# A routed feed-forward on one core: a third up bank, products and copies further behind, and stores as 1 KB rows

## The chip, the core and the metric

The kernel runs on one core of a Trainium2 chip. The metric is the device time of one execution in microseconds. TensorE (PE in the profile) does the matrix products, VectorE (DVE) and ScalarE (ACT) the element-wise work, GpSimd (POOL) the scatters and gathers, and SyncE (SP) issues the other DMAs.

## What is computed

The reference is one block with two routed feed-forward layers around an attention, over 32 sequences of 256 tokens of width 128.

```python
def ffn(x):                      # x: 8192 tokens x 128
    logits = x @ gate_w.T + expert_bias          # 12 experts, 8 real, 4 "zero"
    topk_logits, topk_idx = top_k(logits, 2)
    topk_w = softmax(topk_logits)
    h = silu(einsum('btd,efd->btef', x, w1))     # 256 hidden
    y = einsum('btef,edf->bted', h, w2)
    return sum_of_chosen(topk_w * y) + w_zero * x

x = x + 0.5 * ffn(layernorm(x))
x = x + attention(layernorm(x))  # 16 heads of 8, a banded prior on the scores
x = x + 0.5 * ffn(layernorm(x))
```

## The kernel before

**Segments and groups.** The tokens of both feed-forward layers are cut into ten segments, 0 to 9: four of 8 tiles of 128 tokens (0, 1, 8, 9) and six of 16 tiles (2 to 7). Segments 0 to 4 are the first layer, 5 to 9 the second. For each segment the kernel routes the tokens, scatters each token to two slots sorted by expert in a DRAM buffer (`xg`), and runs an expert stage over groups of 256 slots (`GS`): 15 groups in a short segment, 23 in a long one. Every group belongs to one expert. The results go to a second DRAM buffer (`yg`), from which GpSimd gathers each token's two rows, and VectorE adds them to the token (`combine`). Expert stages of segments 2 to 7 stand between turns of the attention loop (`PHASES`), so attention's TensorE work waits until a stage has ended (`banks_back`, L527), and the stage begins only after the previous turn (`banks_left`, L519).

**One group, g.** Each engine runs its own list, in order, and counts on semaphores.

- SP: `load_cols` (L329) issues a transposing DMA of 128 KB into one of `RX` = 6 buffers `x_cols`, once the up products of group g-6 are done; `store_y` (L336) stores a finished group. The loop (L353) issues load g and then store g - `AHEAD`, with `AHEAD` = 9; at step `AHEAD` + 3 it also issues six DMAs that bring the operands of the next attention turn (`operand_rows`, L370). Six loads are issued ahead of the stage.
- TensorE: `up` (L463) makes two halves of the hidden values, 256 columns each, in one PSUM bank of `U` = (0, 1); six products, high and low bf16 parts. `down` (L477) makes two tiles of 128 slots in a bank of `Y` = (2, 3); twelve products. In step g it does up products g, then down products g - 2, then whatever the plan of the next segment's routing asks for: `turn` (transposes of tokens, L422), `gate` (logits, L431), `ranks` (L435), in the order of L507 to L513.
- ScalarE: `silu` (L772) reads the up bank twice, as f32 into `h_f` (three buffers) and as bf16 into `h_hi` (four). `take_y` (L780) copies the down bank into one of `RY` = 4 buffers `y_rows`, once the store of group g - 4 has landed. In step g it does silu g, in some segments a `zero` expert tile, then copy g - 2.
- VectorE: `low_part` (L1219) subtracts, giving `h_lo`. In step g it does low part g and then the step's share of the next segment's routing (statistics, normalisation, first and second choice, weights, expert bases, slots). The plan (L95) fixes the step of each.

So TensorE's down products of a group wait for VectorE's low part and for the copy of the group two before; up products wait for the silu of the group two before, as there are two up banks.

**The rows of a result.** Down products of tile j cover slots j x 128 to j x 128 + 127 of the group; partition p of `y_rows` holds slot p and slot 128 + p. The store writes two separate rows of 512 bytes for each partition.

**Attention's banks.** `M` = (6, 7): banks 6 and 7 hold attention's transposed tokens, projections and outputs. Bank 7 is also `TF`, where the routing transposes its tokens. Batch 0's tokens and projections are made inside segment 1's stage, in bank 6.

Of the kernel before, what the change touches and what calls it, by code (L numbers as in the profile page):

```python
# [20 lines left out]
P = 128  # L21
# [22 lines left out]
def build(nc, x, wq, bq, wk, bk, wv, bv, wo, bo, lam, gate, ebias, w1, w2, ident, tri, prior, out, reach):  # L44
# [79 lines left out]
    with ExitStack() as ctx:  # L124
# [168 lines left out]
        def _(sp):  # L293
# [42 lines left out]
            def store_y(q, g):  # L336
                n = G0[q] + g
                if g == 0 and q >= 2:
                    used = max((i for i in range(q) if groups[i] == groups[q] and i % 2 == q % 2), default=-1)
                    wait(sp, combined, T0[used + 1])  # L340
                wait(sp, C["y_ready"], n + 1)
                rows = yg[q][g * GS:(g + 1) * GS, :]
                sp.dma_start(rows.rearrange("(j p) d -> p j d", p=P), y_rows[:, n % RY]).then_inc(y_out[n % RY], 16)

# [5 lines left out]
            out_tiles = out.rearrange("(n p) d -> p n d", p=P)  # L350
            AHEAD = RX + 3

# [56 lines left out]

        U, Y, GR, TF = (0, 1), (2, 3), 4, 7  # L410
        ST, MX, PV, M = (0, 1), (2, 3, 4), 5, (6, 7)
        RK = 256

        @block.tensor
        def _(pe):
# [47 lines left out]
            def up(q, g, e):  # L463
                n = G0[q] + g
                pe.wait_ge(cols_in[n % RX], 16 * (n // RX + 1))
                wait(pe, C["hi_ready"], n - 1)
                hi, lo = x_cols[:, n % RX, 0, :], x_cols[:, n % RX, 1, :]
                for c in range(2):
                    o = banks[:, U[n % 2], bass.ts(c, GS)]
                    w_hi = w_all[:, bass.ds(e + c * P, P)]  # L470
                    w_lo = w_all[:, bass.ds(e + 256 + c * P, P)]
                    pe.matmul(o, w_hi, hi, start=True, stop=False)  # L472
                    pe.matmul(o, w_hi, lo, start=False, stop=False)  # L473
                    mm = pe.matmul(o, w_lo, hi, start=False, stop=True)  # L474
                mm.then_inc(C["up_done"], 1)
# [17 lines left out]
            def experts(q, nxt=None):  # L493
# [3 lines left out]
                pe.wait_ge(R["owners_ready"], q + 1)  # L497
                for g in range(ng + 2):
                    if g == 0:
# [3 lines left out]
                    if g % 8 == 7 and g + 1 < ng:  # L503
                        held.update(zip(range(g + 1, g + 9), load_owners(q, g + 1)))
                    if 2 <= g < ng + 2:
                        down(q, g - 2, held.pop(g - 2))
                    for what, i in at.get(g, ()):  # L507
# [19 lines left out]
            def banks_back(q, nxt=None):  # L527

                pe.wait_ge(C["hi_ready"], G0[q + 1])
                pe.wait_ge(C["y_ready"], G0[q + 1])  # L530
                if nxt:
                    pe.wait_ge(R["xtf_ready"], K0[nxt + 1])
                    pe.wait_ge(R["ranks_read"], nxt + 1)
# [4 lines left out]
            def turn_tokens_of(b):  # L538
# [4 lines left out]
                for t in range(KT):  # L543
                    mm = pe.transpose(banks[:, M[0], bass.ts(t, P)], a_xn[:, t, :], ident_f[:])
                mm.then_inc(A["xn_turned"], 1)

            def project(b):

                wait(pe, A["xt_ready"], b + 1)
                for which, w_hi, w_lo in ((0, wq_hi, wq_lo), (1, wk_hi, wk_lo)):  # L550
                    o = banks[:, M[0], bass.ts(which, L)]
                    pe.matmul(o, w_hi[:], a_xt_hi[:], start=True, stop=False)
# [194 lines left out]
        def _(act):  # L747
# [18 lines left out]
            def add_zero_expert(q, t):  # L766
# [3 lines left out]
                               scale=z_scale[:, q % 2, t:t + 1]).then_inc(R["zero_added"], 1)  # L770

            def silu(q, g):  # L772
                n = G0[q] + g
                wait(act, C["up_done"], n + 1)
                wait(act, C["lo_ready"], n - 2)
                act.activation(h_f[:, n % 3, :], banks[:, U[n % 2], :], ACT.Silu)  # L776
                wait(act, C["down_done"], n - 3)
                act.activation(h_hi[:, n % 4, :], banks[:, U[n % 2], :], ACT.Silu).then_inc(C["hi_ready"], 1)  # L778

# [7 lines left out]
            def experts(q, nxt=None, zero=()):  # L787
                ng = groups[q]
                at = plan(nxt)
                for g in range(ng + 2):  # L790
                    if g < ng:
                        silu(q, g)
                    if 4 <= g:
                        for i in zero[g - 4:g - 3]:
                            add_zero_expert(*i)
                    if 2 <= g < ng + 2:
                        take_y(q, g - 2)
                    for what, i in at.get(g, ()):
# [18 lines left out]
            def token_cols_of(b):  # L817

                wait(act, A["xn_turned"], b + 1)
                wait(act, A["v_done"], b)  # L820
                act.activation(a_xt_hi[:], banks[:, M[0], 0:L], ACT.Copy).then_inc(A["xt_hi_ready"], 1)

            def high_part(b):
# [3 lines left out]
                for which in range(2):  # L827
                    i = act.activation(kq_hi[:, which, :], banks[:, M[0], bass.ts(which, L)], ACT.Identity,
                                       bias=bias_col[:, which:which + 1])
# [233 lines left out]
        def _(dve):  # L1063
# [287 lines left out]
            def token_low(b):  # L1351

                wait(dve, A["xt_hi_ready"], b + 1)
                dve.tensor_tensor(a_xt_lo[:], banks[:, M[0], 0:L], a_xt_hi[:], ALU.subtract).then_inc(A["xt_ready"], 1)

            def low_part_of(b):

                wait(dve, A["kq_hi_ready"], b + 1)
                for which in range(2):
                    i = dve.scalar_tensor_tensor(kq_lo[:, which, :], banks[:, M[0], bass.ts(which, L)],  # L1360
                                                 bias_col[:, which:which + 1], kq_hi[:, which, :], ALU.add, ALU.subtract)
# [121 lines left out]
```

## Time and profile before

| | us |
|---|---|
| median of 3 runs | 1200.27 (1199.32 to 1204.29) |
| the profiled execution | 1204.33 |
| its span | 1202.4 |
| TensorE busy | 918.0 (76%) |
| VectorE busy | 902.6 (75%) |
| ScalarE busy | 717.6 (60%) |
| GpSimd busy | 627.3 (52%) |

The span is the time from the first to the last instruction of the program on the core; the execution takes 1.9 us more. Busy shares are averages over stages of different kinds: the ten expert stages take some 415 us of the span together, and the rest is attention, routing and the two ends. In this text a stage is named by its segment. Matrix products overlap, so TensorE's busy time and the mean of one product say less than the distance from one group's start to the next.

### The profile page before, as it was taken

The page shows a single profiled execution, that of the slowest core. Times are in us where ns is not written, and L with a number is a line of the kernel's source. Part 1 is how long each engine was busy: PE and PEld are TensorE (multiplying, and loading weights), DVE is VectorE, ACT ScalarE, POOL GpSimd, SP SyncE. Part 2 cuts the span into 40 slices and gives each one's busy share as a digit, 9 for nine tenths or more (in the row PEclk, how much of TensorE's full clock was granted, in tenths as well). Part 3 has the DMA queues.
Part 4 walks back from the last instruction along what each step waited for, and adds up shares of the span by engine and source line. Part 5 has one row for each costly group of instructions (what it writes and reads, how often), then busy time and mean ns, then how long its engine had stood idle before and what let it go on. Part 6 is the DMA issues. An engine that isn't in the chain of part 4 may idle for free.

```text
span 1202.4 us, 37493 instructions
## 1 busy us (share of the span) xinstructions
PE 918.0 (76%) x13558; PEld 622.6 (52%) x13558; DVE 902.6 (75%) x2405; ACT 717.6 (60%) x1486; POOL 627.3 (52%) x697
## 2 busy tenths in 40 slices
PE   2278588888868888788888878889888888785770
PEld 1257344575557454574444754545664456443660
DVE  5558778787866888877888779888868876775634
ACT  2177445668656756678556676656677466742760
POOL 1576357504765544445443555455545536763745
PEclk9998679899988999899989999999999899997895
DMA  8366266353247211462112651112551158341574
GB/s 255 81 147 119 81 196 190 89 124 92 75 93 157 74 51 55 102 149 75 50 54 64 131 128 59 52 59 73 116 139 55 59 112 173 97 92 36 144 155 114
DMA packets 248881, 125.30 MB, mean 104 GB/s; under 512 B 124384, under 2 KB 238925, under 8 KB 248448
## 3 DMA queue, kind: packets, MB, share of 16 engines
q1 hardware_dynamic: 232320, 94.01, 30.9%
q0 software_dynamic: 16384, 28.89, 10.6%
q8 instruction: 116, 1.90, 0.7%
q14 instruction: 61, 0.50, 0.1%
HBM read 36.25 MB, written 65.31 MB: 84 GB/s over the span
## 4 chain that ended last, share of the span: by engine, by line
PE 42%; DVE 29%; issue 14%; ACT 6%; DMA 3%; POOL 3%; SPq 1%; DVEq 0%; POOLq 0%; ACTq 0%
DVE row_max L1327 8%; PE banks L594 7%; PE banks L623 7%; PE banks L569 4%; DVE h_lo L1223 3%; PE banks L431 2%; PE banks L472 2%; PE banks L487 2%; PE banks L474 2%; PE banks L473 2%; PE banks L489 2%; PE banks L689 2%; PE banks L490 2%; DMA yg<-y_rows 2%; PE banks L635 2%
## 5 line engine op out<-in xcount | busy, mean ns | idle before, releaser
L849 ACT ACTIVATE probs<-banks 128x512 f32<-128x512 f32 x512 | 278.2, 596 | 206.3 <-PE banks L594 202.3
L1327 DVE TENSOR_REDUCE row_max<-banks 128x2 f32<-128x512 f32 x512 | 328.9, 685 | 62.5 <-PE banks L594 60.8
L938 POOL DMA_INDIRECT big<-yg,slots x256 | 256.8, 1003 | 217.4 <-ACT y_rows L784 67.0
L924 POOL DMA_INDIRECT xg<-xs,slots x256 | 256.5, 1002 | 198.3 <-PE banks L594 118.8
L1223 DVE TENSOR_TENSOR h_lo<-h_f,h_hi 128x512 bf16<-128x512 f32 x198 | 134.0, 688 | 124.6 <-ACT h_hi L778 119.3
L623 PE MATMUL banks<-probs,v_op 128*32 128x256 f32 x2048 | 191.1, 397 | 3.5 <-ACT ot_sb L837 1.7
L594 PE MATMUL banks<-band_parts,thirds 96*32 96x296 bf16 (+2 forms) x4096 | 182.1, 286 | 0.0
L487 PE MATMUL banks<-w_all,h_hi 128*128 x792 | 152.6, 224 | 34.4 <-DVE h_lo L1223 20.6
L776 ACT ACTIVATE h_f<-banks 128x512 f32<-128x512 f32 x198 | 119.7, 605 | 95.7 <-PE banks L474 93.4
L569 PE MATMUL banks<-q_op,k_op 32*128 32x256 bf16 x1024 | 122.8, 283 | 51.8 <-issue 43.8
L472 PE MATMUL banks<-x_cols,w_all 128*128 128x256 bf16 x396 | 116.1, 293 | 44.4 <-DMA x_cols<-xg 14.3
L489 PE MATMUL banks<-w_all,h_hi 128*128 x792 | 148.3, 224 | 0.0
L490 PE MATMUL banks<-w_all,h_lo 128*128 x792 | 147.4, 223 | 0.0
L594 PEld LDWEIGHTS banks<-band_parts,thirds 96*32 96x32 bf16 x4096 | 99.6, 98 | 60.4 <-issue 60.4
L561 PE MATMUL banks<-k_op,q_in 32*128 32x256 bf16 x1024 | 124.7, 287 | 7.7 <-DVE row_max L1327 5.2
L778 ACT ACTIVATE h_hi<-banks 128x512 bf16<-128x512 f32 x198 | 119.5, 604 | 0.0
L473 PE MATMUL banks<-x_cols,w_all 128*128 128x256 bf16 x396 | 116.4, 294 | 0.0
L474 PE MATMUL banks<-x_cols,w_all 128*128 128x256 bf16 x396 | 116.2, 293 | 0.0
L784 ACT ACTIVATE y_rows<-banks 128x256 f32<-128x256 f32 x198 | 78.6, 397 | 53.2 <-DMA yg<-y_rows 30.3
L487 PEld LDWEIGHTS banks<-w_all,h_hi 128*128 128x128 bf16 x792 | 79.4, 100 | 52.9 <-issue 48.5
L569 PEld LDWEIGHTS banks<-q_op,k_op 32*128 32x128 bf16 x1024 | 42.0, 92 | 121.0 <-issue 106.2
L623 PEld LDWEIGHTS banks<-probs,v_op 128*32 128x32 f32 x2048 | 82.1, 114 | 13.9 <-issue 9.3
(173 smaller groups left out, 1629.5 us busy)
## 6 DMA issues: line engine op xcount, KB each, us to landing
yg<-y_rows SPq DMA_DIRECT2D x198, 128.0 KB
k_op<-kq_kept SPq DMA_DIRECT2D x96, 64.0 KB
q_in<-kq_kept SPq DMA_DIRECT2D x96, 64.0 KB
xg<-zeros SPq DMA_DIRECT2D x2, 2944.0 KB
xg<-xs,slots POOLq DMA_INDIRECT x256
big<-yg,slots POOLq DMA_INDIRECT x256, 2.7
kq_kept<-kq_hi SPq DMA_DIRECT2D x32, 128.0 KB
kq_kept<-kq_lo SPq DMA_DIRECT2D x32, 128.0 KB
```

The source lines that it names most:

```text
L473: pe.matmul(o, w_hi, lo, start=False, stop=False)
L487: pe.matmul(o, h_hi[:, n % 4, cols], w_hi, start=c == 0 and j == 0, stop=False, skip_group_check=True)
L489: pe.matmul(o, h_hi[:, n % 4, cols], w_lo, start=False, stop=False, skip_group_check=True)
L490: mm = pe.matmul(o, h_lo[:, n % 4, cols], w_hi, start=False, stop=c == 1, skip_group_check=True)
L569: return pe.matmul(banks[:, ST[u % 2], bass.ts(k, L)], k_op[r:r + 32, par, g, bass.ts(kt, P)], q_op[r:r + 32, g, :], start=k == 0, stop=Tr ...
L594: return pe.matmul(banks[32 * r:32 * r + 32, bank, :].rearrange("p (k c) -> p k c", k=2)[:, :, c0:c1], thirds[:], bc(band_parts[:, first:f ...
L623: mm = pe.matmul(banks[32 * j:32 * j + 32, PV, bass.ts(k, L)], v_op[:, par, kt, J * (2 * gp + k) + j, :], probs[:, w // 2 % 2, j, bass.ts( ...
L849: act.activation(probs[:, q % 2, u % 4, :], banks[:, ST[u % 2], :], ACT.Exp).then_inc(A["exp_done"], 1)
L924: pool.indirect_dma_start(xg[q], bass.IndirectOffsetOnAxis(slots[:, q % 4, c, t:t + 1], 0), xs[:, q % 2, t, :], None, bounds_check=groups[ ...
L938: pool.indirect_dma_start(y_back[:, i, c, :], None, yg[q], bass.IndirectOffsetOnAxis(slots[:, q % 4, c, t:t + 1], 0)).then_inc(gathered[i] ...
L1223: dve.tensor_tensor(h_lo[:, n % 4, :], h_f[:, n % 3, :], h_hi[:, n % 4, :], ALU.subtract).then_inc(C["lo_ready"], 1)
L1327: dve.tensor_reduce(row_max[:, gp, :, qt, j], banks[:, MX[(16 * b + v) % 3], :].rearrange("p (k c) -> p k c", k=2), AX.X, ALU.max).then_in ...
```

## The change

Four things change.

- Three up banks: `U` = (0, 1, 6), and up products wait for the silu of the group three before. As bank 6 is now used in every expert stage, batch 0's attention tokens and projections, which are made inside segment 1's stage, move to bank 7 (`cols_bank`), and the end of that stage also waits until they are read.
- Down products come three groups behind up products (`BEHIND` = 3), copies four groups behind silus.
- `AHEAD` is 11, so a store is issued after the load eleven groups further on, and `operand_rows` at step 14 instead of 12.
- The store writes, for each partition, one row of 1 KB, which is two neighbouring slots. For that, partition p must hold slots 2p and 2p + 1: the two silus read the up bank with a stride of two elements (`by_parity`) and write even slots ahead of odd ones, and the down products are as before.

```diff
@@ SP
-                sp.dma_start(rows.rearrange("(j p) d -> p j d", p=P), y_rows[:, n % RY]).then_inc(y_out[n % RY], 16)
+                sp.dma_start(rows.rearrange("(p j) d -> p (j d)", p=P),
+                             y_rows[:, n % RY].rearrange("p j d -> p (j d)")).then_inc(y_out[n % RY], 16)
...
-            AHEAD = RX + 3
+            AHEAD = RX + 5
@@ TensorE
-        U, Y, GR, TF = (0, 1), (2, 3), 4, 7
+        U, Y, GR, TF = (0, 1, 6), (2, 3), 4, 7
...
+        BEHIND = 3
+
+        def cols_bank(b):
+
+            return M[0] if b else M[1]
...
-                wait(pe, C["hi_ready"], n - 1)
+                wait(pe, C["hi_ready"], n - 2)
...
-                    o = banks[:, U[n % 2], bass.ts(c, GS)]
+                    o = banks[:, U[n % 3], bass.ts(c, GS)]
...
-                for g in range(ng + 2):
+                for g in range(ng + BEHIND):
...
-                    if 2 <= g < ng + 2:
-                        down(q, g - 2, held.pop(g - 2))
+                    if g >= BEHIND:
+                        down(q, g - BEHIND, held.pop(g - BEHIND))
...
+                if q == 1:
+                    pe.wait_ge(A["kq_ready"], 1)
@@ ScalarE
+            def by_parity(ap, slots=False):
+
+                return ap.rearrange("p (c s j) -> p c j s" if slots else "p (c j s) -> p c j s", c=2, j=2)
...
-                act.activation(h_f[:, n % 3, :], banks[:, U[n % 2], :], ACT.Silu)
+                u = by_parity(banks[:, U[n % 3], :], True)
+                act.activation(by_parity(h_f[:, n % 3, :]), u, ACT.Silu)
                 wait(act, C["down_done"], n - 3)
-                act.activation(h_hi[:, n % 4, :], banks[:, U[n % 2], :], ACT.Silu).then_inc(C["hi_ready"], 1)
+                act.activation(by_parity(h_hi[:, n % 4, :]), u, ACT.Silu).then_inc(C["hi_ready"], 1)
...
-                for g in range(ng + 2):
+                for g in range(ng + BEHIND + 1):
...
-                    if 2 <= g < ng + 2:
-                        take_y(q, g - 2)
+                    if g > BEHIND:
+                        take_y(q, g - BEHIND - 1)
```

Left out here: the places where attention's token and projection steps name `banks[:, cols_bank(b), ...]` in place of `banks[:, M[0], ...]`.

## Rows read from the trace of the kernel before

**Rows 1.** Stretches view, segment 5's stage. Columns: engines' busy us, PEclk, DMA, GB/s:

```profile
662.40:711.20 48.80, 40.87 (x479) 35.09 (x479) 36.85 (x118) 34.11 (x75) 27.58 (x27) 0.97 0.71 143
```

**Rows 2.** Timeline, VectorE, segment 5. Columns: start, us, instruction, count [idle before]:

```profile
685.80 0.69 DVE L1223 TENSOR_TENSOR h_lo<-h_f,h_hi 128x512 bf16<-128x512 f32 x1 [0.70 <-ACT h_hi L778]
...
702.78 1.94 DVE L1223 TENSOR_TENSOR h_lo<-h_f,h_hi 128x512 bf16<-128x512 f32 x3
```

**Rows 3.** Timeline, TensorE, segment 5, first routing transposes:

```profile
673.04 0.66 PE L422 MATMUL banks<-ident_f,xn 128*128 128x128 f32 x4 [1.46 <-DVE xn L1109]
```

**Rows 4.** Source view of line 784: what ScalarE waited for, us and times:

```profile
  DMA yg<-y_rows: 30.3, 25
```

**Rows 5.** Timeline, TensorE, segment 4, free running:

```profile
531.21 0.27 PE L472 MATMUL banks<-x_cols,w_all 128*128 128x256 bf16 x1
...
531.86 0.22 PE L487 MATMUL banks<-w_all,h_hi 128*128 x1
...
532.53 0.27 PE L472 MATMUL banks<-x_cols,w_all 128*128 128x256 bf16 x1
```

**Rows 6.** Timeline, ScalarE, segment 4, the same stretch:

```profile
532.06 0.60 ACT L776 ACTIVATE h_f<-banks 128x512 f32<-128x512 f32 x1
...
533.03 0.39 ACT L784 ACTIVATE y_rows<-banks 128x256 f32<-128x256 f32 x1
533.39 0.60 ACT L776 ACTIVATE h_f<-banks 128x512 f32<-128x512 f32 x1
```

**Rows 7.** Timeline, TensorE, end of segment 5's stage:

```profile
707.00 0.27 PE L472 MATMUL banks<-x_cols,w_all 128*128 128x256 bf16 x1
...
709.81 0.23 PE L487 MATMUL banks<-w_all,h_hi 128*128 x1 [0.42 <-ACT y_rows L784]
...
711.24 0.26 PE L569 MATMUL banks<-q_op,k_op 32*128 32x256 bf16 x1 [0.52 <-issue]
```

**Rows 8.** Timeline, ScalarE, end of segment 5's stage:

```profile
710.76 0.38 ACT L784 ACTIVATE y_rows<-banks 128x256 f32<-128x256 f32 x1 [0.94 <-PE banks L490]
```

**Rows 9.** Timeline, all engines, segment 0:

```profile
74.29 0.38 ACT L784 ACTIVATE y_rows<-banks 128x256 f32<-128x256 f32 x1 [1.74 <-DMA yg<-y_rows]
...
74.92 0.23 PE L487 MATMUL banks<-w_all,h_hi 128*128 x1 [1.20 <-ACT y_rows L784]
```

**Rows 10.** Timeline, SP's queue, segment 7:

```profile
969.64 0.43 SPq L368 DMA_DIRECT2D kq_kept<-kq_lo  x1
...
990.84 1.20 SPq L334 DMA_TRANSPOSE x_cols<-xg  x1
...
992.71 1.23 SPq L334 DMA_TRANSPOSE x_cols<-xg  x1
...
998.71 0.60 SPq L343 DMA_DIRECT2D yg<-y_rows  x1
```

**Rows 11.** Source views of lines 1400 and 1410. Columns: ns min/median/max, first and last start:

```profile
L1400 DVE TENSOR_TENSOR o_n<-banks,rden x32: 424/425/426, 185.3 to 1091.1; 128x256 f32<-128x256 f32 x32
...
L1410 DVE TENSOR_TENSOR x_all<-banks,x_all x32: 406/414/425, 193.5 to 1093.6; 128x256 f32<-128x256 f32 x32
```

**Rows 12.** Timeline, ScalarE, segment 3:

```profile
367.19 0.38 ACT L784 ACTIVATE y_rows<-banks 128x256 f32<-128x256 f32 x1 [3.22 <-DMA yg<-y_rows]
```

**Rows 13.** Timeline, VectorE, segment 3:

```profile
369.08 0.69 DVE L1223 TENSOR_TENSOR h_lo<-h_f,h_hi 128x512 bf16<-128x512 f32 x1 [3.52 <-ACT h_hi L778]
```

**Rows 14.** Timeline, SP's queue, segment 9:

```profile
1140.70 13.18 SPq L334 DMA_TRANSPOSE x_cols<-xg  x10
```

**Rows 15.** Timeline, GpSimd, last gathers:

```profile
1175.34 1.00 POOL L938 DMA_INDIRECT big<-yg,slots  x1 [5.54 <-DVE x_all L1216]
```

**Rows 16.** Timeline, TensorE, end of segment 1's stage:

```profile
132.63 0.22 PE L661 MATMUL banks<-wv_hi,a_xt_hi 128*128 128x128 bf16 x1 [2.90 <-DVE slot_e L1184]
```

**Rows 17.** Timeline, TensorE, segment 3:

```profile
368.12 1.74 PE L431 MATMUL banks<-gate_t,xt_f 128*128 128x12 f32 x8 [2.01 <-ACT xt_f L753]
```

**Rows 18.** Stretches view, in segment 3's stage, columns as in rows 1:

```profile
367.20:375.20 8.00, 7.08 (x47) 6.24 (x48) 3.42 (x8) 4.91 (x11) 2.88 (x3) 0.57 0.70 163
```

More of the change, by code:

```diff
@@ L543, in turn_tokens_of @@
                 for t in range(KT):
-                    mm = pe.transpose(banks[:, M[0], bass.ts(t, P)], a_xn[:, t, :], ident_f[:])
+                    mm = pe.transpose(banks[:, cols_bank(b), bass.ts(t, P)], a_xn[:, t, :], ident_f[:])
                 mm.then_inc(A["xn_turned"], 1)
@@ L550, in project @@
                 for which, w_hi, w_lo in ((0, wq_hi, wq_lo), (1, wk_hi, wk_lo)):
-                    o = banks[:, M[0], bass.ts(which, L)]
+                    o = banks[:, cols_bank(b), bass.ts(which, L)]
                     pe.matmul(o, w_hi[:], a_xt_hi[:], start=True, stop=False)
@@ L820, in token_cols_of @@
                 wait(act, A["v_done"], b)
-                act.activation(a_xt_hi[:], banks[:, M[0], 0:L], ACT.Copy).then_inc(A["xt_hi_ready"], 1)
+                act.activation(a_xt_hi[:], banks[:, cols_bank(b), 0:L], ACT.Copy).then_inc(A["xt_hi_ready"], 1)
             def high_part(b):
@@ L827, in high_part @@
                 for which in range(2):
-                    i = act.activation(kq_hi[:, which, :], banks[:, M[0], bass.ts(which, L)], ACT.Identity,
+                    i = act.activation(kq_hi[:, which, :], banks[:, cols_bank(b), bass.ts(which, L)], ACT.Identity,
                                        bias=bias_col[:, which:which + 1])
@@ L1353, in token_low @@
                 wait(dve, A["xt_hi_ready"], b + 1)
-                dve.tensor_tensor(a_xt_lo[:], banks[:, M[0], 0:L], a_xt_hi[:], ALU.subtract).then_inc(A["xt_ready"], 1)
+                dve.tensor_tensor(a_xt_lo[:], banks[:, cols_bank(b), 0:L], a_xt_hi[:], ALU.subtract).then_inc(A["xt_ready"], 1)
             def low_part_of(b):
@@ L1359, in low_part_of @@
                 for which in range(2):
-                    i = dve.scalar_tensor_tensor(kq_lo[:, which, :], banks[:, M[0], bass.ts(which, L)],
+                    i = dve.scalar_tensor_tensor(kq_lo[:, which, :], banks[:, cols_bank(b), bass.ts(which, L)],
                                                  bias_col[:, which:which + 1], kq_hi[:, which, :], ALU.add, ALU.subtract)
```

## The prediction

> **What bounds the kernel now.** I read the view by stretches first. An expert stage of 23 groups takes about 49 us, and in segment 5's, which I use as the pattern, VectorE is busy for 36.85 of 48.80 us, TensorE for 40.87, ScalarE for 34.11 [rows 1]: no engine is full, so the waits decide. Two things compete. The first is VectorE's list: it makes the low half of every group and, between groups, routes the next segment. In segment 5's stage it has short gaps only, such as 0.70 us before group 10, and low halves queue behind the routing: three run back to back at 702.78 [rows 2]. TensorE waits for that list, 1.46 us before the first transpose of the routing [rows 3]. The second is the return of the result buffers: ScalarE may not copy group n before the store of group n-4 has landed. That cost it 30.3 us in 25 waits [rows 4], but a wait costs time only where VectorE is not later still.
>
> Where neither interferes, the loop runs at 1.32 us a group: up products start at 531.21, down products at 531.86 (0.65 later), the next up products at 532.53 (0.67 later) [rows 5]. ScalarE needs nearly the same: silu at 532.06, copy at 533.03, next silu at 533.39, 1.33 in all [rows 6]. So in this regime two engines are full and there is no slack to win, only some to lose.
>
> The end of a stage matters as much: attention's first products start at 711.24, 0.48 us after the last copy starts at 710.76 [rows 7, 8]. A late last copy is a late attention.
>
> **The change part by part.**
>
> *Third up bank and down products three behind.* Up products of group n now wait for the silu of n-3, not n-2, and down products of n come after the up products of n+3. This buys one more group of slack against VectorE. But VectorE's list is unchanged and nearly gapless, so what is won is at most its gaps. I take half of the 0.70 us gap [rows 2], 0.3 us in each stage of the pattern (bounds 0 and 0.7, since the gaps in front of the later low halves follow the list itself).
>
> *Copies four behind.* This part closes a loop that was open. With two down banks, down products of group n wait for the copy of n-2. Before, at step m TensorE needed the copy that ScalarE made at its step m-2. Now it needs the copy of ScalarE's step m-1, which stands behind the silu of m-1, which needs the up products of m-1. The loop in rows: up products to silu 531.21 to 532.06, 0.85; silu to copy 532.06 to 533.03, 0.97; copy to down products that wait for it 74.29 to 74.92, 0.63; down products to next up products 0.67 [rows 5, 6, 9]. That is 3.12 us for two groups, 1.56 a group in place of 1.32. Before, the same chain served three groups, 1.04, and bound nothing.
>
> In a pattern stage VectorE's list hides this until its routing ends; after it some six groups remain: 6 x 0.24 = +1.4 us. In the same stretch the old order lost some 1.2 us: three low halves in a queue at 702.78 [rows 2] mean that VectorE was about two groups late, 2.6 us, and two-behind covers about one group, 1.3, before the up products stand still behind the waiting down products. Three-behind saves that (an estimate from these rows; bounds 0 and 1.4). The drain grows. Before it was 707.00 to 710.76, 3.76 us from the last up products to the last copy [rows 7, 8]. Now: 0.85 + 0.97 + 0.63 to down products 20, 0.95 to their copy (as 709.81 to 710.76), 0.63 to down products 22, 0.95 to the copy: 4.98, or +1.2 us. Sum for a pattern stage: 1.4 - 1.2 + 1.2 - 0.3 = +1.1 (bounds 0 and 2.6). Segments 2, 4, 5 and 6 have the same lists, so four of them: +4.4.
>
> *1 KB rows.* The store has the same 128 KB in 128 pieces in place of 256. The nearest row is the second kq_kept store, 128 rows of 1 KB right behind another: 0.43 us on SP. A load and a store together take 1.87 us now (loads at 990.84 and 992.71), of which the load is 1.20 [rows 10]; with 0.43 for the store and the same small gaps the pair is about 1.70 (bounds 1.60 and 1.87). It counts only where SP sets the pace: segments 7 and 9. The price is the strided read: ScalarE's two silus read every second f32 of a bank. The nearest row is VectorE's: 256 strided PSUM elements (8 of every 32) take 424 ns, 256 contiguous ones 414 [rows 11]. So I count nothing; the upper bound is a rival.
>
> The Trainium skill speaks against this edit: "Advanced Engine Details and Errata", section Memory Cachelines, gives PSUM lines of two f32 values and asks that every two consecutive elements be contiguous for best throughput. By it the silus would slow down; VectorE's rows do not agree, and no row shows ScalarE at a stride.
>
> *Stores eleven behind loads.* Store n is issued after load n+11, not n+9. The copy that needs its landing is also two groups later, so the slack is the same in groups; in time the store moves by two loads on SP. The six operand DMAs move with it, and stand ahead of store 3 as before.
>
> In segment 3 the operand DMAs made store 3 late: ScalarE's copy of group 7 waited 3.22 us [rows 12] and VectorE idled 3.52 us before group 10 [rows 13] against 0.70 in the pattern. Now the copy comes two groups later, past the gate products, and VectorE's first choice covers the rest: -2.8, less a new wait of some 0.7 (between 0 and 1.3) in front of the rank products, plus the pattern's 1.1: -1.0.
>
> In segment 7 routing is light and SP runs without a pause, store 3 at 998.71 behind operand DMAs [rows 10]. It moves about 3.4 us later (two loads with their gaps, 2.5, and an estimated 0.9 because load 14 waits for up products 8), the copy's need two groups of 1.87, 3.7 later; eleven pairs then save 0.17 each, 1.9. With 1.2 of drain: -0.3 - 1.9 + 1.2 = -1.0.
>
> In segment 9 ten loads take 13.18 us before store 0 [rows 14]; now twelve, +2.6, against two groups of loop time, 3.1; five pairs of 0.17; drain 1.2: 2.6 - 3.1 - 0.9 + 1.2 = -0.2 (bounds -2 and +1.5). Here the end counts fully: sixteen gathers start at 1175.34, behind the last landing [rows 15].
>
> Segments 0, 1 and 8 count nothing, +-1 each: nobody on the path waits for their last copy. After segment 1, TensorE waits 2.90 us for VectorE's slot arithmetic [rows 16], which covers a copy that is 1.2 later; should that cover go, it costs the 1.2.
>
> Sum: +4.4 - 1.0 - 1.0 - 0.2 = +2.2 us. Against its own time: the profiled execution took 1204.33 us (a span of 1202.4 and 1.9 around it), 4.1 above the median of 1200.27; so 1206.5 there and **1202.5** as a median.
>
> **The rivals.**
>
> *Slower: TensorE's clock falls in the longer idle.* Down products 3 used to fill part of the wait before the first routing transpose; now they come after it, and the 1.46 us of idle [rows 3] becomes at least 0.67 longer, 2.1. In segment 3 an idle of 2.01 us [rows 17] stood ahead of a stretch where the granted clock was 0.57 of full for 8.00 us [rows 18], mostly the 1.2 GHz level. A fall of half that length costs up to 0.43 x 4 = 1.7 us where TensorE is on the path, in five stages 8.5: 1202.5 + 8.5 = **1211.0**. It decides if the idle stretch passes the 1.46 us that the pattern stage survived at full clock. Against it: a fall during a VectorE-bound stretch is hidden.
>
> *Faster: the store wait was the bound.* If half of ScalarE's 30.3 us of store waits [rows 4] are on the path, because the low halves follow late silus as in segment 3, and quicker stores with two groups more of distance remove them, then 1202.5 - 15 = **1187.5**. Segment 3 speaks for it; segment 5, where such waits end before VectorE's list does, against.
>
> *Much slower: the strided read costs double.* 512 columns take 0.60 us and 256 take 0.39 [rows 6], so twice the columns would be +0.42 for each silu, +0.84 a group. ScalarE's 1.33 becomes 2.17, over the 2.12 that a stage averages (48.80 / 23); with some 7 us of fill and drain a long stage takes 57, +8, a short one some +6: 6 x 8 + 4 x 6 = 72, 1202.5 + 72 = **1274.5**. It is this mechanism that the skill's rule above would bring.
>
> *The store does not get shorter.* If the pair stays at 1.87 us, because the pieces are cut again or SP waits for the load's pieces, segments 7 and 9 lose 1.9 and 0.9: **1205.3**.
>
> **How the numbers follow.** 0.50 for the forecast, 0.20 for the clock, 0.20 for the store wait, 0.07 for the unshortened store, 0.03 for the strided read. A measurement of this kernel tells about 0.5% (6 us) from no change. Faster than that: 0.20. Within: 0.50 + 0.07 = 0.57. Slower: 0.20 + 0.03 = 0.23. The forecast's own bounds: four stages at 0 or 2.6 in place of 1.1 are -4.4 and +6, the odd three +-3, segments 3, 7 and 9 some +-4, together about +-6 where they don't all fall on one side. The range reaches to both middle rivals with little beyond: 1186 to 1213; only the strided read and the outer halves of those two lie outside.
>
> **What would show it.** In the changed profile: silus of 0.60 us still (strided read free); store issues of SP near 0.43 and load pairs near 1.7 us; free running groups at 1.56 in place of 1.32, with TensorE's down products waiting for the copy; 4.9 us from the last up products to the last copy in segment 5; no long store wait in segment 3; VectorE's low halves 4 to 9 of segment 5 at the same distances. The prediction is wrong if free groups still run at 1.32 (then the stages are shorter), if the granted clock falls in segments 2 to 6 where it did not, or if ScalarE's silus lengthen.

## The result and the profile after

The changed kernel took 1229.87 us (median of 10 runs, 1222.07 to 1235.83) against 1202.33 us of the kernel before, run beside it. The ratio is 1.0216, with a 95% interval of 1.0184 to 1.0248: slower by 27.5 us, where the prediction on record said 1202.5 us, with a range that ended at 1213. The profiled execution took 1232.87 us, of which 1231.0 is span.

The ten expert stages, each taken from the start of its first up products to the start of its last copy, are together 445.7 us long in the profiled execution; before they were 413.8. That is +31.9 for a span that grew by 28.6, so the loss is made in the stages, and a little is given back between them. It is not in the long stages alone: the four short ones (segments 0, 1, 8 and 9) are 3.8, 6.0, 2.9 and 4.5 us longer, segment 2 4.3, segments 4 to 7 2.2 to 2.7 each, segment 3 0.7. A longer stage is not yet lost time. From first up products to the first up products of the next stage (for segment 9, to the end), segment 0 is 1.5 us longer, segment 1 6.1, segment 9 4.8, and segment 8, with its stage 2.9 us longer, is 0.1 shorter.

The stretches view of segment 5's stage after the change (columns as in [rows 1]):

```profile
678.48:729.40 50.92, 43.33 (x479) 36.43 (x479) 36.80 (x118) 33.92 (x75) 27.63 (x26) 0.93 0.57 136
```

VectorE and ScalarE have the same work as in [rows 1] (36.80 and 33.92 us busy), so nothing was added to do. TensorE is busy longer with the same 479 products, 43.33 us and not 40.87, at a granted clock of 0.93 in place of 0.97; for the rest the stage is longer because engines wait. For whom, the source view of ScalarE's copy (line 797) tells: first what ScalarE waited for ahead of it, then who waited for it, in us and times. It answers to [rows 4].

```profile
  DMA yg<-y_rows: 33.3, 36
  PE banks L496: 16.2, 27
...
  PE banks L493: 36.2, 54
```

Two things are to be read here. ScalarE waits for the landing of stores about as long as before (33.3 us; 30.3 in [rows 4]). But the down products (line 493) now wait 36.2 us for the copy, in 54 places. In the kernel before the same line of that view (its down products are line 487) was

```profile
  PE banks L487: 9.8, 12
```

The copy has become the thing that others wait for.

Segment 9 shows what the later stores do. ScalarE's timeline of the changed kernel, copies of groups 5 and 6 (start, us, instruction, idle before it):

```profile
1184.89 0.39 ACT L797 ACTIVATE y_rows<-banks 128x256 f32<-128x256 f32 x1 [0.57 <-DMA yg<-y_rows]
...
1188.64 0.38 ACT L797 ACTIVATE y_rows<-banks 128x256 f32<-128x256 f32 x1 [2.20 <-DMA yg<-y_rows]
```

and SP's queue in the same segment, which answers to [rows 14]:

```profile
1164.59 16.23 SPq L334 DMA_TRANSPOSE x_cols<-xg  x12
1180.92 0.52 SPq L343 DMA_DIRECT2D yg<-y_rows  x1
1181.49 1.20 SPq L334 DMA_TRANSPOSE x_cols<-xg  x1
1182.73 0.57 SPq L343 DMA_DIRECT2D yg<-y_rows  x1
1183.35 1.20 SPq L334 DMA_TRANSPOSE x_cols<-xg  x1
1184.59 1.50 SPq L343 DMA_DIRECT2D yg<-y_rows  x1
```

Twelve loads go out before store 0, 16.23 us of SP's time instead of 13.18. Copy 5 reuses the buffer of store 1: that store is issued at 1182.73 and the copy starts at 1184.89, 2.16 us later. Copy 6 starts 4.05 us after the issue of store 2, which itself took 1.50 us.

In segment 3 the long store wait of [rows 12] did not go, it turned into several. ScalarE's timeline, copies of groups 8 to 10:

```profile
383.20 0.39 ACT L797 ACTIVATE y_rows<-banks 128x256 f32<-128x256 f32 x1 [0.69 <-DMA yg<-y_rows]
385.79 0.38 ACT L797 ACTIVATE y_rows<-banks 128x256 f32<-128x256 f32 x1 [1.22 <-DMA yg<-y_rows]
389.16 0.38 ACT L797 ACTIVATE y_rows<-banks 128x256 f32<-128x256 f32 x1 [2.01 <-DMA yg<-y_rows]
```

The end of segment 5's stage, last up products and the first products of attention on TensorE, answers to [rows 7]:

```profile
724.00 0.27 PE L478 MATMUL banks<-x_cols,w_all 128*128 128x256 bf16 x1
...
729.47 0.26 PE L577 MATMUL banks<-q_op,k_op 32*128 32x256 bf16 x1 [0.52 <-issue]
```

and the last copy on ScalarE, to [rows 8]:

```profile
728.99 0.38 ACT L797 ACTIVATE y_rows<-banks 128x256 f32<-128x256 f32 x1 [0.52 <-PE banks L496]
```

From 724.00 to 728.99 are 4.99 us, and attention follows the copy by 0.48 as before.

### The profile page after: what moved, and what is told of

Its sections match the earlier page's. It is cut to its first block, busy times and chain, and to the rows that moved or that the text cites. A ratio compares the mean times of both kernels' runs of the same rounds, so it can differ in the third digit from the quotient of the medians.

```text
span 1231.0 us, 37493 instructions
## 1 busy us (share of the span) xinstructions
PE 937.3 (76%) x13558; PEld 630.1 (51%) x13558; DVE 902.6 (73%) x2405; ACT 719.4 (58%) x1486; POOL 623.4 (51%) x697
## 2 busy tenths in 40 slices
DMA packets 223537, 125.30 MB, mean 102 GB/s; under 512 B 124384, under 2 KB 213581, under 8 KB 223104
## 4 chain that ended last, share of the span: by engine, by line
PE 43%; DVE 24%; issue 13%; DMA 7%; ACT 6%; POOL 3%; SPq 3%; DVEq 0%; POOLq 0%; ACTq 0%
DVE row_max L1340 7%; PE banks L602 7%; PE banks L631 6%; DMA yg<-y_rows 4%; PE banks L577 4%; PE banks L493 3%; PE banks L437 2%; PE banks L478 2%; PE banks L495 2%; PE banks L480 2%; PE banks L479 2%; PE banks L697 2%; PE banks L496 2%; DVE stats L1107 2%; DVE x_all L1227 2%
## 5 line engine op out<-in xcount | busy, mean ns | idle before, releaser
L493 PE MATMUL banks<-w_all,h_hi 128*128 x792 | 156.8, 226 | 49.6 <-ACT y_rows L797 36.2
L495 PE MATMUL banks<-w_all,h_hi 128*128 x792 | 150.2, 226 | 0.2
L478 PE MATMUL banks<-x_cols,w_all 128*128 128x256 bf16 x396 | 118.5, 299 | 39.5 <-DMA x_cols<-xg 14.9
L480 PE MATMUL banks<-x_cols,w_all 128*128 128x256 bf16 x396 | 119.1, 301 | 0.0
L479 PE MATMUL banks<-x_cols,w_all 128*128 128x256 bf16 x396 | 118.9, 300 | 0.0
L797 ACT ACTIVATE y_rows<-banks 128x256 f32<-128x256 f32 x198 | 75.9, 390 | 49.8 <-DMA yg<-y_rows 33.3
L631 PEld LDWEIGHTS banks<-probs,v_op 128*32 128x32 f32 x2048 | 82.7, 115 | 14.1 <-issue 9.9
```

The lines of the kernel that those rows point to most:

```text
L493: pe.matmul(o, h_hi[:, n % 4, cols], w_hi, start=c == 0 and j == 0, stop=False, skip_group_check=True)
L495: pe.matmul(o, h_hi[:, n % 4, cols], w_lo, start=False, stop=False, skip_group_check=True)
L631: mm = pe.matmul(banks[32 * j:32 * j + 32, PV, bass.ts(k, L)], v_op[:, par, kt, J * (2 * gp + k) + j, :], probs[:, w // 2 % 2, j, bass.ts( ...
```

## The experiments

All times are medians; ratios are against the kernel before, run beside each, whose median was 1202.0 to 1203.6 us. Three theories stood against each other. **Late stores**: the store of each group goes out two loads later, the four `y_rows` buffers come free later, and copies wait. **Copy loop**: with two down banks the copies four behind tie down products, up products, silus and copies into a ring. **Depth**: the down products three behind cost by themselves.

### Stores nine behind loads again

```diff
-            AHEAD = RX + 5
+            AHEAD = RX + 3
```

> The changed kernel with the stores nine behind the loads again, as before the change; all else as changed. Two theories for the 28 us that it lost. Copy loop: the copies four behind the up products, with only two down banks, make each down product wait for a copy that stands behind the next pair of silus, and all stages pay for that; then this kernel stays within 3 us of the changed one, 1227 to 1232 us. Late stores: the first store of a stage is issued two loads later, so the ring of four y_rows buffers comes free later and the copies wait for it; in segment 9 the first store went out 16.33 us after the first load instead of 13.28, and the copies of groups 4, 5 and 6 started 2.0 to 4.1 us after the issue of stores 0, 1 and 2; then this kernel wins back 2 to 3 us in each of the four short stages and up to 1 us in each of the six long ones, about 1212 to 1222 us.

1218.70 us, ratio 1.0136 (1.0112 to 1.0161): 11.2 us of the 27.5 come back. The source view of the copy in this kernel:

```profile
  DMA yg<-y_rows: 5.3, 5
...
  PE banks L493: 21.7, 44
```

The store waits are nearly gone (5.3 us), as late stores would have it. But 21.7 us of down products that wait for copies stay, and so do 16 us of loss.

### Copies three behind

```diff
-                for g in range(ng + BEHIND + 1):
+                for g in range(ng + BEHIND):
...
-                    if g > BEHIND:
-                        take_y(q, g - BEHIND - 1)
+                    if g >= BEHIND:
+                        take_y(q, g - BEHIND)
```

> The changed kernel with the copies three behind the up products, beside the down products, and not four; the stores stay eleven behind. Copy loop: the down product of a group again waits only for the copy of two groups ahead that ScalarE has done a step earlier, the 36.2 us that the down products waited for copies fall to about 10, the last copy of a stage follows the last up product by 3.7 us and not 5.0, and the time falls by 10 to 25 us to 1205 to 1220 us. Late stores: copies wait for the ring of four buffers as before, the time falls by 3 us at most, 1226 to 1230 us.

1223.34 us, 1.0179 (1.0148 to 1.0210): 6.5 us come back, between the two expectations. The source view says why it is so little:

```profile
  DMA yg<-y_rows: 53.4, 45
...
  PE banks L493: 25.2, 38
```

The copies come a group earlier, the stores do not, and the store waits rise from 33.3 to 53.4 us. With the stores this late, one wait takes the place of the other.

### Eight result buffers

```diff
-    RX, RY = 6, 4
+    RX, RY = 6, 8
```

> The changed kernel with eight y_rows buffers for the copies and not four; all else as changed. A copy then waits for the store of eight groups ahead. Late stores: the 33.3 us that ScalarE waited for stores ahead of its copies fall under 8, and the time falls by 8 to 16 us to 1214 to 1222 us. Copy loop: the waits for stores go, but the down products and copies wait for each other as before, so the time falls by 3 us at most, 1226 to 1230 us.

1219.53 us, 1.0144 (1.0119 to 1.0169). The store waits are gone altogether, and the gain of 10.3 us is nearly that of the earlier stores:

```profile
  PE banks L496: 17.0, 28
  issue: 0.3, 1
...
  PE banks L493: 20.5, 44
```

Here the copy loop can be seen without the stores. TensorE's timeline late in segment 5 of this kernel, the starts of up products (line 478) and of the down products that waited (line 493):

```profile
709.99 0.23 PE L493 MATMUL banks<-w_all,h_hi 128*128 x1 [0.32 <-ACT y_rows L797]
...
710.74 0.27 PE L478 MATMUL banks<-x_cols,w_all 128*128 128x256 bf16 x1
...
712.06 0.27 PE L478 MATMUL banks<-x_cols,w_all 128*128 128x256 bf16 x1
...
713.20 0.23 PE L493 MATMUL banks<-w_all,h_hi 128*128 x1 [0.32 <-ACT y_rows L797]
...
713.95 0.27 PE L478 MATMUL banks<-x_cols,w_all 128*128 128x256 bf16 x1
```

Up products start at 710.74, 712.06 and 713.95: steps of 1.32 and 1.89 in turn, and every second down product waits for a copy. Two groups take 3.21 us, 1.605 a group; the prediction's sum was 3.12 and 1.56, in place of the free 1.32 of [rows 5].

### Eight buffers and copies three behind

The edits of the two kernels before this one together.

> The changed kernel with eight y_rows buffers and with the copies three behind, beside the down products. Eight buffers alone gave 1219.5 us and left 20.5 us of waits of the down products for copies. Copy loop: those waits fall under 5 us, and the time comes to 1203 to 1211 us. Rival, depth: it is the down products three behind that cost, as each stage fills and drains one step longer, whatever the copies do; then the time stays at 1214 to 1220 us.

1197.81 us, 0.9965 (0.9942 to 0.9988), better than either expectation: with the stores out of the way, the place of the copies is worth 21.7 us.

```profile
  PE banks L496: 14.6, 31
  issue: 0.3, 1
...
  PE banks L493: 3.1, 10
```

The down products' waits for copies are down to 3.1 us, and late in segment 5 the up products start 1.32 us apart:

```profile
698.29 0.27 PE L478 MATMUL banks<-x_cols,w_all 128*128 128x256 bf16 x1
...
699.61 0.27 PE L478 MATMUL banks<-x_cols,w_all 128*128 128x256 bf16 x1
```

(each group has two such rows, of which the first is shown). Depth falls as a cause: the down products are still three behind here.

### Stores nine behind loads and copies three behind, four buffers

> The changed kernel with the stores nine behind the loads and the copies three behind, so that of the change only the third up bank, the down products three behind and the 1 KB rows are left. If late stores and the copy loop are the whole loss, and each was only partly seen with the other in place (11.2 us and 6.5 us of some 28), this kernel comes to 1200 to 1208 us. Depth: 1211 to 1217 us.

1200.51 us, 0.9986 (0.9963 to 1.0010), the same as before within the measurement. What is left of the change in it (third up bank, down products three behind, 1 KB rows) neither costs nor gains what can be told. So, by the medians, the two delays are the whole loss, and they overlap. Taken in one order: copies a group later 1200.5 to 1218.7, +18.2, then stores two loads later to 1229.9, +11.2. In the other: stores first, to 1223.3, +22.8, then copies +6.5.

### Copies three behind in the kernel before

```diff
-                for g in range(ng + 2):
+                for g in range(ng + 3):
...
-                    if 2 <= g < ng + 2:
-                        take_y(q, g - 2)
+                    if g >= 3:
+                        take_y(q, g - 3)
```

> The kernel before with the copies three groups behind the up products instead of two, the down products staying two behind; stores nine behind, four buffers. This closes the same loop over the two down banks as the changed kernel, without its other parts. Copy loop: the waits of down products for copies rise from 9.8 to 25 us or more, the stages drain 1.2 us later, and the time rises by 10 to 18 us, to 1213 to 1221 us. By the sum on record the loop is paid for by about six groups of the long stages alone, and this kernel stays under 1209 us.

1208.98 us, 1.0075 (1.0050 to 1.0100). The loop costs there too, but 7.0 us, less than I expected from it; the time lies just inside the bound of 1209 us that the sum on record set. So this run alone does not speak for a loop that costs more than the sum said; that rests on the pairs of the changed kernel (+18.2 and, with eight buffers, +21.7).

```profile
  DMA yg<-y_rows: 12.4, 12
...
  PE banks L487: 27.2, 46
```

The down products' waits for copies rise as expected (9.8 to 27.2 us), while the store waits fall from 30.3 to 12.4, which gives a part back; the rest of the difference to 18 to 22 us was not taken apart.

### Stores eleven behind loads in the kernel before

```diff
-            AHEAD = RX + 3
+            AHEAD = RX + 5
```

> The kernel before with the stores eleven behind the loads and nothing else. Late stores: with four buffers the copies of each stage's first groups wait for stores that go out two loads later; the waits of ScalarE for stores rise from 30.3 us to 50 or more and the time rises by 8 to 16 us, to 1210 to 1218 us. The sum on record counted this part at a gain of some 2 us, by the stalls at the start of segments 3, 7 and 9: 1198 to 1202 us.

1233.02 us, 1.0262 (1.0223 to 1.0300): this one line costs 31 us, as much as the whole change and twice what I expected.

```profile
  DMA yg<-y_rows: 79.3, 43
...
  PE banks L487: 16.2, 13
```

Segment 4 shows the ring that it closes. SP's queue there, load 14, the operand DMAs of attention and store 3:

```profile
523.69 1.20 SPq L334 DMA_TRANSPOSE x_cols<-xg  x1
525.00 1.91 SPq L376 DMA_DIRECT2D k_op<-kq_kept  x3
526.95 2.49 SPq L376 DMA_DIRECT2D q_in<-kq_kept  x3
529.49 0.59 SPq L343 DMA_DIRECT2D yg<-y_rows  x1
```

and ScalarE, copy 7 and the silu of group 10 behind it:

```profile
531.65 0.38 ACT L784 ACTIVATE y_rows<-banks 128x256 f32<-128x256 f32 x1 [4.37 <-DMA yg<-y_rows]
531.93 0.59 ACT L753 ACTIVATE xt_f<-banks 128x512 f32<-128x512 f32 x1
532.41 0.60 ACT L776 ACTIVATE h_f<-banks 128x512 f32<-128x512 f32 x1
```

Load 14 refills the buffer that the up products of group 8 read (its turn in the six `x_cols` buffers), so it waits for them; store 3 stands behind it and the six operand DMAs; copy 7 waits for store 3; and ScalarE, which takes its list in order, starts the silu of group 10 only then, 3.66 us after that group's up products ended at 528.75 and two groups after the ones that started the chain.

### The kernel before with 1 KB rows alone

```diff
-                sp.dma_start(rows.rearrange("(j p) d -> p j d", p=P), y_rows[:, n % RY]).then_inc(y_out[n % RY], 16)
+                sp.dma_start(rows.rearrange("(p j) d -> p (j d)", p=P),
+                             y_rows[:, n % RY].rearrange("p j d -> p (j d)")).then_inc(y_out[n % RY], 16)
...
-                act.activation(h_f[:, n % 3, :], banks[:, U[n % 2], :], ACT.Silu)
+                u = by_parity(banks[:, U[n % 2], :], True)
+                act.activation(by_parity(h_f[:, n % 3, :]), u, ACT.Silu)
```

(the second silu likewise)

> The kernel before with the 1 KB rows alone: the silus read their bank by parity of the slot, and the store writes two neighbouring slots in one row. Both theories say that the rows did no harm: silus 0.60 us as before, stores with fewer packets, and since a load and a store together still took 1.87 us on SP in the changed kernel, nearly no gain: 1198 to 1203 us. If the row change were the loss after all (strided reads, or a store that lands later), this kernel would show it: 1212 us or more.

1199.97 us, 0.9987 (0.9965 to 1.0010): no difference that can be measured. The strided read is free, as the source view of this kernel's first silu shows (ns, minimum, median and maximum):

```profile
L782 ACT ACTIVATE h_f<-banks x198: 591/597/742, 60.1 to 1164.6; 128x512 f32<-128x512 f32 x198
```

### The same with eight buffers

The edit of `RY` on top of the last kernel.

> The kernel before with the 1 KB rows and eight y_rows buffers. The copies of the kernel before, too, wait for the store of four groups ahead, 26.8 us in all with 1 KB rows. If these waits lie on the path of the short stages and the ends of the long ones, the time falls by 4 to 10 us, to 1190 to 1196 us; if other waits stand right behind them (the down products' for the low parts, the loads), it stays within 3 us of 1200.

1196.10 us, 0.9957 (0.9932 to 0.9982). The 26.8 us of store waits of the kernel with 1 KB rows go to nothing, and the time falls by 3.9. The intervals of the two kernels overlap (0.9965 to 1.0010 and 0.9932 to 0.9982), so even the 3.9 is not sure; in the order of before most of such a wait was hidden.

### Three down banks, copies four behind

```diff
-    RX, RY = 6, 4
+    RX, RY = 6, 8
...
-        U, Y, GR, TF = (0, 1, 6), (2, 3), 4, 7
+        U, Y, GR, TF = (0, 1), (2, 3, 6), 4, 7
...
-                wait(pe, C["hi_ready"], n - 2)
+                wait(pe, C["hi_ready"], n - 1)
...
-                wait(pe, C["y_ready"], n - 1)
+                wait(pe, C["y_ready"], n - 2)
```

(with `U[n % 2]` and `Y[n % 3]` to match)

> The changed kernel with eight y_rows buffers and with the third bank given to the down products (three down banks, two up banks); copies stay four behind, down products three behind. If the loop runs through the down banks, a down product now waits for the copy of three groups ahead, the 20.5 us of such waits fall under 5, and the time falls from 1219.5 to 1195 to 1206 us although the copies stand as late as before. If the late place of the copies costs by itself (longer drains, later stores, gathers that wait for them), it stays above 1212 us. In both cases the last copy of a stage still follows the last up product by about 5 us.

1196.09 us, 0.9945 (0.9926 to 0.9964), 23.4 us less than with eight buffers alone. The copies stand as late as in the change; only the bank moved from the up products, which did not need it, to the down products, which did. What waited for the copy, in the source view:

```profile
  PE banks L493: 2.3, 8
```

That shows the loop itself, and that it runs through the two down banks. The drain shortened too, from 4.99 to 4.08 us in segment 5, which I had not expected: it was the same loop.

### Eight buffers, copies three behind, stores nine behind

> The changed kernel with eight buffers, copies three behind and the stores nine behind the loads. With eight buffers no copy waits for a store, so the place of the stores should only move what the sum on record counted for it: with eleven (1197.8 us) segments 3 and 7 should be about 1 us shorter each than with nine. Sum on record: this kernel is 1 to 3 us slower, 1199 to 1201 us. Late stores: nine lets the last stores and the gathers that follow them go earlier, no loss, 1194 to 1198 us.

1197.68 us, 0.9971 (0.9947 to 0.9995), against 1197.81 with the stores eleven behind. With enough buffers the distance of the stores makes no difference that can be told, and the intervals are too wide for the gain that the prediction saw in segments 3 and 7 (about 1 us each). In the two profiles, counted to the next stage, segment 3 is 2.0 us longer with nine and segment 7 2.0 us shorter, so no such gain shows.

### The best of the set

The kernel before with 1 KB rows, eight buffers and the third up bank; products and copies two behind and stores nine behind, as before.

> The kernel before with 1 KB rows, eight y_rows buffers and the third up bank; down products and copies two behind, stores nine behind. Without it 1196.1 us. The third bank lets an up product run while two silus are due, but the down products of two groups ahead, which stand between the ups, still wait for their low parts: a gain of 0 to 4 us, 1192 to 1197 us. If the third bank is what makes the down products late, a loss shows: 1200 us or more.

1193.26 us, 0.9920 (0.9888 to 0.9953): faster than both kernels. Beside the kernel without the third bank (1196.10, 0.9957) the intervals overlap, so the bank's own share is not settled.

## Why the prediction was wrong

A count orders the store waits of these kernels. Load m waits for up products m - 6; store k is issued behind load k + A; copy k + R reuses its buffer; and the next silu on ScalarE, of group k + R + C + 1, stands behind that copy (A: stores behind loads, R: buffers, C: copies behind). From the up products at the start to the silu at the end are S = 7 + R + C - A groups.

| kernel | A, R, C | S | store waits of ScalarE, us | time, us |
|---|---|---|---|---|
| before, stores eleven | 11, 4, 2 | 2 | 79.3 | 1233.02 |
| changed, copies three | 11, 4, 3 | 3 | 53.4 | 1223.34 |
| changed | 11, 4, 4 | 4 | 33.3 | 1229.87 |
| before | 9, 4, 2 | 4 | 30.3 | 1202.33 |
| before, 1 KB rows | 9, 4, 2 | 4 | 26.8 | 1199.97 |
| changed, stores nine, copies three | 9, 4, 3 | 5 | 20.6 | 1200.51 |
| before, copies three | 9, 4, 3 | 5 | 12.4 | 1208.98 |
| changed, stores nine | 9, 4, 4 | 6 | 5.3 | 1218.70 |
| the six with eight buffers | | 7 to 9 | 0 | 1193 to 1220 |

By its own steps:

**Stores eleven behind, "the slack is the same in groups": right as a count, wrong as a price. This is a step that failed.** S is 4 in both kernels and the waits came out alike (30.3 and 33.3 us). But I concluded that equal waits cost equal time, and wrote gains of 1.0, 1.0 and 0.2 for segments 3, 7 and 9. Before, eight buffers took away 26.8 us of such waits and won 3.9 us; in the changed kernel they took away 33.3 and won 10.3, and with the copies three behind 53.4 and 25.5. My reading, which no run isolates, is that a late copy now holds the down products of the next step, which in the same loop hold the next silu, where before there was a step in between. The measured share of this edit is +11.2 beside late copies, +22.8 without them, and +31 alone. The profiles of the two kernels that differ in it alone (changed, with stores nine and eleven behind) put the loss where the gains were written: to the start of the next stage or the end, segments 3, 7 and 9 take 2.7, 3.5 and 3.4 us more with eleven.

**Copies four behind, the closed loop: the mechanism right, and its price a group; the short stages left out.** The loop was forecast at 1.56 us a group and measured at 1.605; the drain of segment 5 at 4.98 and measured at 4.99. From up products 15 to 22 of segment 5 the kernel with eight buffers takes 11.68 us and the one with copies three behind 10.20, +1.5 where the forecast for that stretch was +1.4. That the routing hides the loop in all that comes ahead held too: from the first up products to up products 15 the same two kernels differ by -1.3 to +0.4 us in segments 2, 3, 4, 6 and 7. Only segment 5 is 3.3 us longer there (36.28 and 33.02), and 3.1 of that stand where TensorE's clock differs. From up products 6 to up products 8 (stretches view, columns as in [rows 1]), with eight buffers and then with copies three behind as well:

```profile
680.71:689.55 8.84, 8.84 (x58) 8.09 (x57) 7.69 (x20) 3.92 (x8) 4.85 (x4) 0.52 0.28 70
```

```profile
669.22:674.93 5.71, 5.71 (x57) 5.26 (x56) 5.47 (x15) 3.89 (x8) 4.89 (x5) 0.83 0.29 74
```

In the first the granted clock is 0.52, nearly all of it the 1.2 GHz level, in the second 0.83, and TensorE is busy throughout both. What the sum left out is the short stages: segments 0, 1 and 8 were counted at nothing, because nobody waits for their last copy, but the loop holds all their groups. The four short stages are 9.6 us of the 20.5 by which the stages of that pair differ, and 7.1 us counted to the start of the next stage or the end. For segment 8 alone nothing was right (+0.2 there, -0.1 in the changed kernel); for segments 0 and 1 it was not (+1.2 and +4.0, and in the changed kernel +1.5 and +6.1). In three of these stages the loop is longer still, since ScalarE puts a zero expert between silu and copy in segments 0, 1 and 8. Its timeline in segment 0 in the changed kernel:

```profile
77.15 0.59 ACT L791 ACTIVATE h_hi<-banks 128x512 bf16<-128x512 f32 x1
77.63 0.49 ACT L777 ACTIVATE x_all<-x_all,z_bias,z_scale 128x128 f32<-128x128 f32 x1
78.01 0.38 ACT L797 ACTIVATE y_rows<-banks 128x256 f32<-128x256 f32 x1
```

The copy starts 0.86 us after the second silu instead of 0.48 (as 715.29 to 715.77 in segment 5 with eight buffers); from 58.15 to 82.59, fourteen steps, the up products came 1.75 us apart on average, and 1.62 in the kernel before (58.11 to 80.78).

**Third up bank and down products three behind: credited with 1.5 us in each of five stages (1.2 and 0.3; segment 3 has them in "the pattern's 1.1"), 7.5 in all; not found in the time. This is the other step that failed.** With the delays undone the time is that of before (0.9986). The 1.2 us themselves are in the profile: from up products 15 to 22 segments 2, 4, 5 and 6 take 11.36, 11.36, 11.44 and 11.98 us before, and 10.04, 10.07, 10.09 and 10.66 with stores nine and copies three behind. They are lost elsewhere: in the same two profiles the ten drains, from the last up products to the last copy, are together 10.0 us longer, and segment 1, counted to the next stage, 4.1. Why segment 1 is so was not taken apart. As for the 0.3 us, the waits of down products for low halves did fall (20.6 us before, 9.1 in the changed kernel), but VectorE's list went on as before: low halves 4 to 9 of segment 5 start at the same distances, from 690.11 to 700.37 and before from 674.16 to 684.42, and the next one comes 1.91 us later, 1.38 before.

**1 KB rows: the strided read at nothing was right, by luck; the shorter store was not.** The row that the nothing rested on did not test it: VectorE's 8 of every 32 elements in [rows 11] lie side by side, so every two of them are neighbours, and ScalarE's every second element are not. That the silus do not slow down (597 and 598 ns) was seen only afterwards. A store that stands between loads still takes 0.57 us, and two stores in such a row are 1.81 and 1.86 us apart in segment 9 (1180.92, 1182.73, 1184.59). So the rival "the store does not get shorter" came true beside the rest, with its 2.8 us in a loss of ten times that.

**The clock rival: its condition came true, its price did not show.** In segment 5 TensorE idled 2.19 us before the first routing transposes (1.46 in [rows 3]; the forecast was 2.1), and the granted clock was 0.78 in the stretch from 684.70 to 692.40. But VectorE's list kept its pace there, as said above. Averaged over the ten stages the granted clock is 0.935 before, 0.921 after, and 0.914 with stores nine and copies three behind, which takes the time of before; so the clock is not the loss. In one stage it was some 3 us: segment 5 with eight buffers, above.

**The faster rival, the store wait as the bound:** some 4 us of it could be had in the order of before, by buffers, not 15, and the change did not reach for it.

Set against the runs, the sum of +2.2 comes apart like this. Its pieces of the loop are +15.4 (1.4 in five stages and 1.2 of drain in seven), its stores -2.9 (-2.1 in segment 3, -0.3 in 7, -0.5 in 9), its credit for bank and depth -7.5, and its shorter stores -2.8. Measured in one order are +18.2 for the copies, +11.2 for the stores behind them, and -1.8 for all the rest, where the sum had -10.3. So the loop was 2.8 us short, the stores 14.1 and the credits 8.5. In the other order the stores are +22.8 and the copies +6.5: the stores are then short by 25.7, and the loop is priced 8.9 too high. In both the stores are the larger miss. The argument for a short stage, that nobody waits for its end, was checked against the end alone and never against its groups.

## What to carry to other kernels

Count a ring in whole turns before moving any member of it: which buffer closes it, how many groups one turn spans, and how many of its steps are in-order queues; a step moved two later on both sides keeps the count and can still put the wait where nothing covers it. Where work is put off by a group, ask which buffers it holds longer: here copies put off needed a third down bank (23.4 us), and stores put off needed more result buffers (10.3 us). A wait is worth what stands behind it, not its length: the same 27 to 33 us cost some 4 us in one order, and that not clear of the noise, and 10 in the other.

## What was not expected of the hardware

A store's issue on SP did not follow the number of its pieces: the packets of the whole run fell from 248881 to 223537, but a store between two loads stayed at a median of 0.57 us. Stores right behind another store went from 0.36 to 0.32; that the median over all 198 fell further, from 0.573 to 0.45, is because 110 of them now follow another store, and 90 did before. From the issue of store 1 of segment 9 to the start of the copy that waited for it were 2.16 us (1182.73 to 1184.89). ScalarE read every second f32 of a PSUM bank at the same pace as neighbouring ones, 597 against 598 ns for 512 columns. "Advanced Engine Details and Errata" of the Trainium skill, section Memory Cachelines, asks that every two consecutive elements of PSUM be contiguous for best throughput; for ScalarE this case's trace does not agree, and the measurement decides.
